# Two edge gathers whose indices outside the pair's tile are made to point behind the table

## What was changed

In the table stage, the source index of an edge whose destination lies outside the pair's tile gets 8192 added, so that it points behind the tables of 6272 rows. The gathers get a bound of 6271 and skip indices above it. Two parts of the buffers of the second stage, which a skipped row would leave unwritten, are set to zero ahead of it. (The gather of a branch for widely spread scores, which these data don't take, gets the bound too.)

```diff
+AWAY = 1 << 13
...
                 for s in range(NU):
                     pool.indirect_dma_start(GU[:, j * NU + s, :], None, hTab,
-                                            bass.IndirectOffsetOnAxis(ap=IDXU[:, j * NU + s:j * NU + s + 1], axis=0)).then_inc(rows_in[j], 16)
+                                            bass.IndirectOffsetOnAxis(ap=IDXU[:, j * NU + s:j * NU + s + 1], axis=0),
+                                            bounds_check=T * P - 1, oob_is_err=False).then_inc(rows_in[j], 16)
...
             nc.gpsimd.memset(A[:, 0:T * ROW], 0.0).then_inc(h2_zero, 1)
+            step.at += 2 * T
+            step(nc.gpsimd.memset(A[:, r20:r20 + NS * ROW], 0.0))
+            step(nc.gpsimd.memset(G[:, 2 * NS * ROW - 64:2 * NS * ROW], 0.0))
...
                 for s in range(NS):
                     pool.indirect_dma_start(ROWS2[j % 3][:, s, :], None, zTab,
-                                            bass.IndirectOffsetOnAxis(ap=IDX[:, j % 3, s:s + 1], axis=0)).then_inc(rows2_in[j % 3], 16)
+                                            bass.IndirectOffsetOnAxis(ap=IDX[:, j % 3, s:s + 1], axis=0),
+                                            bounds_check=T * P - 1, oob_is_err=False).then_inc(rows2_in[j % 3], 16)
...
                 step(nc.vector.tensor_scalar(tf[:, s, 0, :], tg[:, s, 0, :].bitcast(i32), cols[:, 3, j:j + 1], None, ALU.subtract))
                 step(nc.vector.tensor_copy(tf[:, s, 1, :], tg[:, s, 1, :].bitcast(i32)))
+                step(nc.vector.tensor_scalar(tf[:, s, 2, :], tf[:, s, 0, :], 0.0, None, ALU.is_lt))
+                step(nc.vector.scalar_tensor_tensor(tf[:, s, 2, :], tf[:, s, 0, :], float(P - 1), tf[:, s, 2, :], ALU.is_gt, ALU.add))
+                step(nc.vector.scalar_tensor_tensor(tf[:, s, 1, :], tf[:, s, 2, :], float(AWAY), tf[:, s, 1, :], ALU.mult, ALU.add))
                 nc.vector.tensor_copy(tf[:, s, 2, :], tg[:, s, 2, :]).then_inc(tabf_ready, 1)
```

More of the change, by code:

```diff
@@ L602, in _ @@
                     pool.sem_inc(gather_turn, 1)
-                    pool.indirect_dma_start(mrow, None, zTab, bass.IndirectOffsetOnAxis(ap=cidx[:, 0:1], axis=0)).then_inc(mrow_in, 16)
+                    pool.indirect_dma_start(mrow, None, zTab, bass.IndirectOffsetOnAxis(ap=cidx[:, 0:1], axis=0),
+                                                bounds_check=T * P - 1, oob_is_err=False).then_inc(mrow_in, 16)
                 pool.wait_ge(mrow_in, SUB * GROUPS * 16)
```

## What the kernel has to compute

```python
# layer 0, graph part: h = layernorm(x)
msgs = edge_vals[:, None] * h[edge_src]
agg  = segment_sum(msgs, edge_dst, num_segments=N)
# (then two linear layers with batch norm, and a mixture of experts)

# layer 1, graph part: attention over the edges, h = layernorm(x)
z = einsum('ni,hio->nho', h, W)                      # 4 heads of 64
e = leaky_relu(e_src[src] + e_dst[dst])
m = segment_max(e, dst); e_exp = exp(e - m[dst])
alpha = e_exp / segment_sum(e_exp, dst)[dst]
out = segment_sum(alpha[:, :, None] * z[src], dst)
# (then attention over learned slices)
```

## The kernel as it stood

| | before |
|---|---|
| median of 3 runs | 5432.62 us (5426.26 to 5433.5) |
| the profiled execution | 5433.44 us, span 5431.1 us |
| busy | TensorE 3729.8, VectorE 3316.1, ScalarE 1045.5, GpSimd 3609.6 us |
| granted TensorE clock, mean | 0.78 of full speed |
| software DMA queue (the gathers) | 161456 packets, 444.68 MB, 29.1% of 16 engines |
| chain of waits, by engine | GpSimd 34%, TensorE 27%, issue 22%, VectorE 8%, DMA 4% |

### Its profile

How to read it: one execution, slowest core, us unless ns; L and a number is a source line. 1 busy time by engine, 2 the same in 40 slices (tenths; PEclk the granted TensorE clock), 3 DMA queues, 4 the chain that set the end, 5 groups by cost and what they waited for, 6 DMA issues and landing times.

```text
span 5431.1 us, 88609 instructions
## 1 busy us (share of the span) xinstructions
PE 3729.8 (69%) x19908; PEld 2910.0 (54%) x19909; DVE 3316.1 (61%) x10791; ACT 1045.5 (19%) x4274; POOL 3609.6 (66%) x3742
## 2 busy tenths in 40 slices
PE   5666666666666666779976666666666666666598
PEld 3555555555555555346655455554555555555356
DVE  5556555555656555773346666666666666666774
ACT  2210000000000000331132222222222222222132
POOL 4777777777777777113337777777777777777550
PEclk7777777777777777979986767777777777777798
DMA  5333333333333333100025555555555555555001
GB/s 161 104 104 104 103 104 104 103 104 104 104 103 104 104 104 104 22 16 0 0 67 154 153 153 152 153 153 153 152 153 152 153 153 153 150 155 137 13 0 47
DMA packets 227673, 585.48 MB, mean 108 GB/s; under 512 B 64755, under 2 KB 92901, under 8 KB 227470
## 3 DMA queue, kind: packets, MB, share of 16 engines
q0 software_dynamic: 161456, 444.68, 29.1%
q1 hardware_dynamic: 66014, 138.99, 7.9%
HBM read 563.17 MB, written 20.26 MB: 107 GB/s over the span
## 4 chain that ended last, share of the span: by engine, by line
POOL 34%; PE 27%; issue 22%; DVE 8%; DMA 4%; DVEq 2%; ACT 1%; POOLq 1%; SPq 0%; ACTq 0%
POOL G L618 17%; PE PB L1527 12%; POOL A L618 9%; POOL G L561 7%; DMA G<-hTab,IDX 4%; PE PB L1604 3%; PE PB L1617 3%; DVE A L752 2%; PE PB L1804 2%; PE PB L1729 2%; PE PB L1736 2%; DVEq L413 1%; PE PB L1530 1%; DVE A L762 1%; DVE S L750 1%
## 5 line engine op out<-in xcount | busy, mean ns | idle before, releaser
L561 POOL DMA_INDIRECT G<-hTab,IDX x1664 | 1593.9, 958 | 547.7 <-issue 437.6
L1527 PE MATMUL PB<-S,G 128*128 128x128 f32 x6656 | 1276.2, 353 | 771.2 <-DMA G<-hTab,IDX 310.9
L1527 PEld LDWEIGHTS PB<-S,G 128*128 128x128 f32 x6656 | 1118.9, 254 | 861.6 <-DVE A L762 446.4
L618 POOL DMA_INDIRECT G<-zTab,IDX x1112 | 1102.5, 991 | 406.2 <-issue 404.7
L762 DVE TENSOR_TENSOR A<-A,PB 128x384 f32 x832 | 457.6, 550 | 692.3 <-PE PB L1530 690.7
L1697 PE MATMUL PB<-A,w 128*128 128x260 f32 x1664 | 626.5, 513 | 347.1 <-DVE w L1092 340.2
L1697 PE MATMUL PB<-A,S 128*128 128x260 f32 x1664 | 704.8, 593 | 208.8 <-DVE A L1097 207.9
L750 DVE TENSOR_SCALAR S<-iota,DLS,WS 128x128 f32<-128x128 f32 x1664 | 586.6, 353 | 183.9 <-issue 98.6
L618 POOL DMA_INDIRECT A<-zTab,IDX x552 | 565.7, 1025 | 168.2 <-issue 167.6
L1697 PEld LDWEIGHTS PB<-A,S 128*128 128x128 f32 x1664 | 471.3, 299 | 332.3 <-issue 230.0
L1697 PEld LDWEIGHTS PB<-A,w 128*128 128x128 f32 x1664 | 398.6, 254 | 459.9 <-DVE w L1092 360.2
(11 more groups left out here) (328 smaller groups left out, 4179.7 us busy)
## 6 DMA issues: line engine op xcount, KB each, us to landing
A<-dlTab SPq DMA_DIRECT2D x208, 512.0 KB
G<-hTab,IDX POOLq DMA_INDIRECT x1664
G<-zTab,IDX POOLq DMA_INDIRECT x1112
A<-zTab,IDX POOLq DMA_INDIRECT x552
zTab<-G SPq DMA_DIRECT2D x49, 130.0 KB, 1.9
hTab<-G SPq DMA_DIRECT2D x49, 128.0 KB, 1.7
XH<-in_x_dram SPq DMA_DIRECT2D x3, 2048.0 KB, 16.1
out_dram<-XH SPq DMA_DIRECT2D x48, 128.0 KB
```

What stands on the lines that cost most here:

```text
L561: pool.indirect_dma_start(GU[:, j * NU + s, :], None, hTab, bass.IndirectOffsetOnAxis(ap=IDXU[:, j * NU + s:j * NU + s + 1], axis=0)).then ...
L618: pool.indirect_dma_start(ROWS2[j % 3][:, s, :], None, zTab, bass.IndirectOffsetOnAxis(ap=IDX[:, j % 3, s:s + 1], axis=0)).then_inc(rows2_ ...
L1527: nc.tensor.matmul(PB[g][:, k * P:(k + 1) * P], GU[:, j * NU + g * SUB + b, k * P:(k + 1) * P], S[:, g, b, :], start=(b == 0), stop=(b == ...
```

## On the chip

Change in run time: +2.4%.

The changed kernel takes 5559.99 us (median of 4 runs, 5559.34 to 5560.45) against 5430.85 us before (5426.26 to 5433.5, 4 runs on the same chip): a ratio of 1.0239, 95% interval 1.0221 to 1.0256. It is 129 us slower. The granted TensorE clock is 0.78 of full speed in both.

The account below looks back on a forecast made before the run. The prediction took GpSimd, starting 3328 gathers one after another, to bound the kernel wherever the change acts. It added 8 us of VectorE work to 5433 us, with skipped rows bringing next to nothing: 5441 us, range 5395 to 5510.

Parts of the forecast that it names:

- What bounds the kernel: Gather groups on GpSimd: 3328 gathers start one after another, 0.95 us of work and 0.30 us of gap, none waiting for data.
- Nearly all: Idle time just before the three gather groups, 547.7 + 406.2 + 168.2 us, claimed to be nearly all put down to issue.
- 5433 + 8: Forecast sum: 5433 us plus 8 us for added VectorE operations in the table stage, giving 5441 us.
- the way to the slower side: Gathers on GpSimd: the check makes each 15 ns longer, 3328 add 50 us, time 5491 us; slower had chance 0.38.
- the rival's 15 ns: Extra time per gather if the check costs: 50 us over 3328 gathers, time 5491 us; slower had chance 0.38.
- The register write is hidden: Between gathers on GpSimd: a register instruction for the bound may be needed and fits in the 0.30 us gap.
- Fewer rows bring nothing: Gathers in the edge stages: 6% of the rows no longer moved, which alone brings next to nothing.
- a way to 5248 us: Gathers: if 0.95 us were proportional to rows, 25984 rows at 7.4 ns give back 193 us; faster had chance 0.22.
- The start: VectorE in the table stage: 21 added operations at about 0.39 us make 8 us and delay the first gather.

## Review

### Why the prediction was wrong

The prediction was 5441 us, range 5395 to 5510, most likely no difference; the kernel took 5560 us.

- **What bounds the kernel: right in the main.** The forecast held that GpSimd issues 3328 gathers one after another in both edge stages, 0.95 us each and 0.30 us between them, and that nothing else sets the pace. The first stage grew by 76.6 us, and 1664 gathers longer by 46 ns in the mean (958 to 1004) make 76.5. Two readings were too strong. "Nearly all" of the idle time put down to issue is 438 of 548 us in the first stage; the other 110 us are waits for ScalarE. And a gather's busy time isn't GpSimd's alone: in the second stage 92 us of it are time in which VectorE's operations held it, as the last point here says.
- **The step that failed: the check itself was given no price.** The sum was "5433 + 8", with each gather's duration unchanged; a costlier check stood only as the way to the slower side, at 15 ns a gather. It is the main cause of the outcome. With the bound alone, no row skipped and nothing else changed, the shortest gather rose from 942 to 994 ns and the median from 947 to 998, and the kernel took 5551.1 us where the kernel before took 5437.7 on that chip: 113 us of the 129. The start gives another 8; the last 8 are not resolved, as the two ratios' intervals overlap (1.0192 to 1.0226 and 1.0221 to 1.0256) and the profiled spans differ by 4.7 us in all. No row of the trace before could show this price, as no gather there has a bound; the rival's 15 ns rested on nothing measured and was 3.4 times too small, and with it the top of the range.
- **The register write is hidden: right.** It was argued that another instruction of the queue fits into the 0.30 us between gathers, as a wait and a semaphore update did. (The two rows of the trace in that gap, 0.04 us each, both belong to waits; the argument stands with them.) There is a write of 29 ns for each gather. With the bound held in one register and 3327 writes gone, the time was 5551.5 us, the same. The 51 ns are in the gather's own work. The Trainium skill, "DMA: Bandwidth & Descriptors", "SWDGE vs HWDGE vs iDMA", says that for a DMA issued from GpSimd a processor core runs code that computes the descriptors. By that, an added check would be added code in the gather's own duration, which the traces agree with, but the 51 ns are from them alone.
- **Fewer rows bring nothing: right, and more so than argued.** The forecast expected that skipping 6% of the rows would not help, and left a way to 5248 us if a gather's duration followed its rows. With the bound in the middle of the tables, so that about half of all rows were skipped, the software queue moved 212.6 MB in place of 444.7 and a gather took 1003 ns in place of 1004. So neither the traffic (29.1% of the DMA engines before) nor the count of rows inside a gather set the pace.
- **The start: right.** 21 operations on VectorE were put at 8 us; the first gather starts 8.3 us later. The two memsets on GpSimd (1.8 and 0.15 us) end 67 us before the stage that needs them.
- **What the forecast didn't have: the two stages pay differently.** At 51 ns, 3328 gathers make 170 us, but the two stages grew by 77 + 47 = 124. In the first, gathers ran near their floor and paid almost all of it. In the second, many were already held by VectorE's product of rows and scores (0.68 us, three to a body of eight gathers): one that started 0.03 us after it took 1.47 us. With the bound alone, at a pace of 1.30 us, 53 gathers started in the first 0.30 us of a product where 97 had, and what all gathers last beyond their floor fell from 92 to 51 us; 35 of these 41 us are in gathers that start during the product. When the product was cut from 512 to 8 columns, the bound's price in that stage rose from 43 to 78 us, and the kernel's to 151 us.

With the right price the sum would have been 5433 + 8 + 170 = 5611 us if nothing offset it. The second stage paid 38 us less than 85 and the first 8 less, and the parts between and after the stages came out 6 us shorter, which gives 5559.

### What to carry to other kernels

Where the issue of gathers bounds a kernel, count gathers, not rows or bytes: half of the rows skipped changed nothing (1003 for 1004 ns), while an option that lengthens every gather by 51 ns cost 2%. What could pay is to leave out whole gathers, 1.25 us each at this pace; that wasn't tried. An option on an instruction that runs 3328 times on the critical path needs a measured price before anything is built around it. A price times a count need not come out in full where the engine is also held by another one, as the new pace changes how often the two meet: here one stage paid 90% of it and the other 55%.

### What the runs showed of the hardware

- A bound on an indirect DMA of 128 rows costs 51 ns of GpSimd's time (947 to 998 ns in the median), with or without skipped rows, for rows of 1024 and of 1040 bytes, and whether the bound is written to its register each time or once.
- Skipped rows leave the packets of the queue at 161456, whether 6% or half of the rows are skipped; only the bytes fall (444.7, 418.0 and 212.6 MB).
- A gather that starts during a VectorE product of two operands of 128x512 fp32 is longer by what is left of the product's first 0.55 us (0.52, 0.28 and 0.08 us more at 0.03, 0.26 and 0.47 us into it). Shortening the product to 8 columns took 57 us off the second stage, 34 ns a gather.
- A TENSOR_SCALAR of VectorE (128x256, fp32 in, bf16 out, 0.35 us) lengthens a gather that starts during it too, by up to 0.27 us: 29 us over 210 gathers in the kernel before. A VectorE sum with one operand in PSUM (128x260 fp32, 0.42 us) doesn't: of 182 gathers that start during it none is more than 9 ns over 947.
